# Attention in pairs of score tiles: one exponential, one rounding copy, one maximum and one remainder for two neighbouring tiles

**Profile.** How to read it: one execution, slowest core, us unless ns; L and a number is a source line. 1 busy time by engine, 2 the same in 40 slices (tenths; PEclk the granted TensorE clock), 3 DMA queues, 4 the chain that set the end, 5 groups by cost and what they waited for, 6 DMA issues and landing times.

```text
span 484.8 us, 7667 instructions; the slowest of 8 cores (477.4 to 484.8 us)
## 1 busy us (share of the span) xinstructions
PE 444.4 (92%) x1926; PEld 326.1 (67%) x1926; DVE 320.3 (66%) x504; ACT 253.5 (52%) x456; POOL 142.6 (29%) x113
## 2 busy tenths in 40 slices
PE   5876999998899998899996968999998999999997
PEld 4255167776577766677762636788887888888885
DVE  2351469989898987879889884745538665433433
ACT  0353128888788878587787836532213533333310
POOL 5158002451231346635456332131068000000000
PEclk9799599999899999899999879999999999999999
DMA  7778162343406163341513130652121244233102
GB/s 196 239 192 284 45 149 81 78 90 84 94 17 145 29 140 114 79 99 34 133 25 110 33 90 12 185 175 89 49 81 45 95 167 173 88 102 116 43 2 87
DMA packets 28538, 49.57 MB, mean 102 GB/s; under 512 B 6608, under 2 KB 6736, under 8 KB 28496
## 3 DMA queue, kind: packets, MB, share of 16 engines
q1 hardware_dynamic: 28496, 49.08, 36.1%
HBM read 29.92 MB, written 2.10 MB: 66 GB/s over the span
## 4 chain that ended last, share of the span: by engine, by line
PE 71%; DVE 11%; issue 6%; DMA 5%; ACT 4%; SPq 2%; DVEq 0%; ACTq 0%
PE ps L605 17%; PE ps L499 17%; PE ps L530 6%; PE ps L443 5%; PE ps L395 5%; PE ps L521 4%; PE ps L481 4%; PE ps L417 4%; PE ps L483 4%; DMA stack<-staging 3%; PE ps L453 3%; DVE p_lo L872 3%; DVE neg_max L911 2%; DMA wt_raw_attn<-wt_attn 2%; SPq L1202 1%
## 5 line engine op out<-in xcount | busy, mean ns | idle before, releaser
L1070 POOL TENSOR_TENSOR p_lo<-p_full,p_hi 128x512 fp32r<-128x512 f32 x48 | 69.2, 1443 | 151.3 <-ACT p_full L745 150.7
L911 DVE TENSOR_REDUCE neg_max<-ps 128x1 f32<-128x512 f32 x128 | 86.4, 682 | 32.2 <-PE ps L530 31.8
L738 ACT ACTIVATE p_hi<-ps 128x512 fp32r<-128x512 f32 x128 | 77.0, 602 | 36.8 <-PE ps L521 36.0
L605 PE MATMUL ps<-w_ring,p_hi 128*128 128x512 f32 x384 | 92.0, 389 | 1.3 <-DVE p_hi L1006 1.3
L605 PEld LDWEIGHTS ps<-w_ring,p_hi 128*128 128x128 f32 x384 | 72.0, 188 | 16.7 <-issue 1.7
L745 ACT ACTIVATE p_full<-ps 128x512 f32<-128x512 f32 x128 | 76.4, 597 | 0.0
L872 DVE TENSOR_TENSOR p_lo<-p_full,p_hi 128x512 fp32r<-128x512 f32 x80 | 66.3, 830 | 4.7 <-ACT p_full L745 4.6
L530 PE MATMUL ps<-stack 96*128 96x512 f32 x128 | 54.8, 433 | 9.0 <-DMA stack<-staging 4.9
L481 PE MATMUL ps<-p_hi,v_op 128*65 128x512 f32 x128 | 53.7, 420 | 9.1 <-DVE p_lo L872 7.3
L1004 DVE CAST p_hi<-p_full 128x512 fp32r<-128x512 f32 x32 | 15.6, 487 | 63.5 <-PE ps L605 59.6
L521 PE MATMUL ps<-stack 97*128 97x512 f32 x128 | 53.6, 419 | 1.1 <-DMA stack<-rows 0.6
(11 more groups left out here) (125 smaller groups left out, 551.8 us busy)
## 6 DMA issues: line engine op xcount, KB each, us to landing
raw<-w SPq DMA_DIRECT2D x64, 256.0 KB, 2.8
stack<-staging SPq DMA_DIRECT2D x96, 128.0 KB, 2.4
halves<-u_sb SPq DMA_DIRECT2D x56, 64.0 KB, 2.0
wt_raw_attn<-wt_attn SPq DMA_DIRECT2D x4, 512.0 KB, 10.4
wt_raw_ffn<-wt_ffn SPq DMA_DIRECT2D x4, 512.0 KB, 16.2
xz<-x_part SPq DMA_DIRECT2D x2, 1024.0 KB, 6.1
xz<-x_part SPq DMA_DIRECT2D x2, 512.0 KB, 5.7
w_raw_k<-wk SPq DMA_DIRECT2D x2, 512.0 KB, 13.0
```

Source lines behind the costliest of these rows:

```text
L605: last = pe.matmul(ACC[q][:], r(hid[:, 2 * (i % 2) + a, q * P:(q + 1) * P]), r(w2_ring[:, i % FRING, d, :]), start=(c == 0 and j == 0), st ...
L738: act.activation(r(p_hi[:, tau % 4, :]), ST[tau % 2][:], ACT.Exp, scale=SCALE)
L911: dve.tensor_reduce(neg_max[:, h // 2 % 2, h % 2, s:s + 1], S[tau % 2][:], AX.X, ALU.max, negate=True).then_inc(max_done, 1)
L1070: pool.tensor_tensor(r(p_lo[:, kt, :]), p_full[:, kt, :], p_hi[:, kt, :], ALU.subtract).then_inc(split_pool, 1)
```

**Starting point.**

| | us |
|---|---|
| median of 3 runs | 487.53 |
| lowest to highest | 484.07 to 488.24 |
| the profiled execution's own time | 486.31 |
| its span, slowest core (1) | 484.8 |
| spans of the other cores | 477.4 to 484.5 |

**Reference program.**

```python
def _modulate(x, shift, scale): return x * (1.0 + scale[:, None, :]) + shift[:, None, :]
shift_a, scale_a = jnp.split(t_emb @ wt_attn + bt_attn, 2, axis=-1)
xn = _modulate(_layernorm(x, ln1_w, ln1_b), shift_a, scale_a)
q, k, v = ...            # xn @ wq + bq and so on, 16 heads of 32
attn = softmax(einsum('bhqd,bhkd->bhqk', q, k) / sqrt(32), axis=-1)
out = einsum('bhqk,bhkd->bhqd', attn, v)
x = x + (out @ wo + bo)
xn = _modulate(_layernorm(x, ln2_w, ln2_b), shift_f, scale_f)
x = x + (gelu(xn @ w1 + b1) @ w2 + b2)
```

**Change tried.** The two ST banks become one tensor of two neighbouring banks, and so do the two S banks. At every even slot TensorE makes two ST tiles and two S tiles; ScalarE takes one exponential of the two ST banks into `p_full` and makes `p_hi` by a copy of `p_full` that rounds; VectorE takes the maxima of both S tiles in one reduction and the remainder of its share of a pair in one subtraction (both tiles, or the first, where GpSimd has the second). `attend` multiplies both tiles of a pair at the end of every odd slot. VectorE's subtraction stands two slots behind the pair's even slot, behind that slot's reduction. The semaphore `full_done` counts the exponentials, `exp_done` the copies, and both and `max_done` count pairs.

```diff
@@ -160,7 +160,9 @@
         def sem(name):
             return whole.enter_context(nc.semaphore(name))
 
-        ps = [whole.enter_context(nc.psum_tensor(f"ps{i}", [P, 512], F32)) for i in range(8)]
+        st_pair, s_pair = (whole.enter_context(nc.psum_tensor(f"{name}_pair", [P, 2, 512], F32)) for name in ("st", "s"))
+        ps = [pair[:, e, :] for pair in (st_pair, s_pair) for e in range(2)]
+        ps += [whole.enter_context(nc.psum_tensor(f"ps{i}", [P, 512], F32)) for i in range(4, 8)]
         ST, S, G, TR, U = ps[0:2], ps[2:4], ps[4:6], ps[6], ps[7]
         ACC, HB, TB = ps[0:4], ps[4:6], ps[6:8]
 
...
@@ -312,11 +314,10 @@
         def splits_on_pool(n):
             return n % SUB in POOL_KT[n // 64]
 
-        def tile_split(eng, n):
-
-            if n >= 0:
-                mine = splits_on_pool(n)
-                wait(eng, split_pool if mine else split_dve, sum(splits_on_pool(m) == mine for m in range(n + 1)))
+        def pair_split(eng, m):
+
+            wait(eng, split_dve, m + 1)
+            wait(eng, split_pool, sum(splits_on_pool(n) for n in range(2 * m + 2)))
 
         def unit_index(kind, b, n):
 
@@ -464,10 +465,10 @@
 
                 def attend(b, live, tau):
 
-                    rel, h, kt = lagging(tau, 3)
-                    if rel in live:
+                    rel, h, kt0 = lagging(tau, 3)
+                    for kt in (kt0, kt0 + 1) if rel in live else ():
                         n = 64 * (b + rel) + SUB * h + kt
-                        tile_split(pe, n)
+                        pair_split(pe, n // 2)
                         if n == 0:
                             wait(pe, mod_done, 2)
                         if kt == 0:
...
@@ -512,25 +513,23 @@
                         pe.wait_ge(head_ones_step, 4)
                     for tau in range(64):
                         t, s = tau // SUB, tau % SUB
-                        if 0 in live:
-
-                            n = 64 * b + tau
-                            wait(pe, exp_done, n - 1)
+                        if 0 in live and tau % 2 == 0:
+
+                            wait(pe, full_done, 32 * b + tau // 2)
                             if s == 0 and t % 2 == 0:
                                 wait(pe, neg_landed[t // 2 % 2], DMA * (4 * b + t // 4 + 1))
-                            pe.matmul(ST[tau % 2][:], r(stack[0:97, 1, t % RING, s * P:(s + 1) * P]),
-                                      r(stack[0:97, 0, t % RING, :]), start=True, stop=True).then_inc(st_ready, 1)
+                            for e in range(2):
+                                pe.matmul(ST[e][:], r(stack[0:97, 1, t % RING, (s + e) * P:(s + e + 1) * P]),
+                                          r(stack[0:97, 0, t % RING, :]), start=True, stop=True).then_inc(st_ready, 1)
                         rel, h = (t + 4) // NH, (t + 4) % NH
-                        if rel in live:
-
-                            m = 64 * (b + rel) + SUB * h + s
-                            wait(pe, max_done, m - 1)
+                        if rel in live and tau % 2 == 0:
+
+                            wait(pe, max_done, 32 * (b + rel) + (SUB * h + s) // 2)
                             if s == 0:
                                 wait(pe, stack_landed[h % RING], 3 * DMA * (2 * (b + rel) + h // RING + 1))
-                            pe.matmul(S[tau % 2][:], r(stack[0:96, 0, h % RING, s * P:(s + 1) * P]),
-                                      r(stack[0:96, 1, h % RING, :]), start=True, stop=True).then_inc(s_ready, 1)
-                        if s == 2:
-                            attend(b, live, tau)
+                            for e in range(2):
+                                pe.matmul(S[e][:], r(stack[0:96, 0, h % RING, (s + e) * P:(s + e + 1) * P]),
+                                          r(stack[0:96, 1, h % RING, :]), start=True, stop=True).then_inc(s_ready, 1)
                         for i, (_, rel, _, _) in enumerate(UNITS):
                             for part, slot in enumerate(unit_slots(b, i)):
                                 if slot == tau and rel in live:
...
@@ -564,7 +563,7 @@
                             condition(1, h, k)
                         if b == -1 and tau in T_TURN_AT:
                             turn_condition(1, T_TURN_AT[tau])
-                        if s != 2:
+                        if tau % 2:
                             attend(b, live, tau)
                         if b == NB - 1 and tau in UP_AT:
                             up(*UP_AT[tau])
...
@@ -612,12 +611,9 @@
 
                 for i in range(STEPS + 1):
                     if i == 0:
-                        attend(NB, {-1}, 0)
                         attend(NB, {-1}, 1)
                     if UP_AT[63][0] < i + 1 < STEPS:
                         up(i + 1)
-                    if i == 1:
-                        attend(NB, {-1}, 2)
                     if i:
                         down(i - 1)
                     if i == SPREAD_STEP:
@@ -730,20 +726,22 @@
                                 if f == 0:
                                     act.wait_ge(mod_done, 2)
                                 modulate_second(b + rel, f, f_bank(f))
-                        if 0 in live:
-
-                            n = 64 * b + tau
-                            wait(act, st_ready, n + 1)
-                            wait(act, av_done, n - 3)
-                            act.activation(r(p_hi[:, tau % 4, :]), ST[tau % 2][:], ACT.Exp, scale=SCALE)
+                        pair = slice(tau % 4, tau % 4 + 2)
+                        if 0 in live and tau % 2 == 0:
+
+                            m = 32 * b + tau // 2
+                            wait(act, st_ready, 2 * m + 2)
+                            pair_split(act, m - 2)
+                            act.activation(p_full[:, pair, :], st_pair[:], ACT.Exp, scale=SCALE).then_inc(full_done, 1)
                         if s == 2:
                             rel, h = (0, t - 1) if t >= 1 else (-1, NH - 1)
                             if rel in live:
                                 copy_u(b + rel, h)
-                        if 0 in live:
-
-                            act.activation(p_full[:, tau % 4, :], ST[tau % 2][:], ACT.Exp,
-                                           scale=SCALE).then_inc(exp_done, 1)
+                        if 0 in live and tau % 2 == 0:
+
+                            wait(act, full_done, m + 1)
+                            wait(act, av_done, 2 * m - 2)
+                            act.activation(r(p_hi[:, pair, :]), p_full[:, pair, :], ACT.Copy).then_inc(exp_done, 1)
                         if b == -1 and tau in T_COPY_AT:
                             copy_condition(1, T_COPY_AT[tau])
                         if b == -1 and tau in W_SPLIT_AT:
...
@@ -865,11 +863,12 @@
                         residual(bb, n, bank)
 
                 def split_probabilities(b, live, tau):
-                    rel, h, kt = lagging(tau, 1)
+                    rel, h, kt = lagging(tau, 2)
                     n = 64 * (b + rel) + SUB * h + kt
-                    if rel in live and not splits_on_pool(n):
-                        wait(dve, exp_done, n + 1)
-                        dve.tensor_tensor(r(p_lo[:, kt, :]), p_full[:, kt, :], p_hi[:, kt, :],
+                    if rel in live and tau % 2 == 0:
+                        mine = slice(kt, kt + 2 - splits_on_pool(n + 1))
+                        wait(dve, exp_done, n // 2 + 1)
+                        dve.tensor_tensor(r(p_lo[:, mine, :]), p_full[:, mine, :], p_hi[:, mine, :],
                                           ALU.subtract).then_inc(split_dve, 1)
 
                 def reciprocals(bb, g):
@@ -902,13 +901,13 @@
                             if evacuated_at(b, i) + 1 == tau and rel in live:
                                 evacuate(b, i)
                         rel, h = (t + 4) // NH, (t + 4) % NH
-                        if rel in live:
+                        if rel in live and tau % 2 == 0:
 
                             bb = b + rel
-                            wait(dve, s_ready, 64 * bb + SUB * h + s + 1)
+                            wait(dve, s_ready, 64 * bb + SUB * h + s + 2)
                             if s == 0 and h % 2 == 0:
                                 wait(dve, neg_turned, 8 * bb + h // 2 - 1)
-                            dve.tensor_reduce(neg_max[:, h // 2 % 2, h % 2, s:s + 1], S[tau % 2][:], AX.X,
+                            dve.tensor_reduce(neg_max[:, h // 2 % 2, h % 2, s:s + 2], s_pair[:], AX.X,
                                               ALU.max, negate=True).then_inc(max_done, 1)
                         split_probabilities(b, live, tau)
                         if 1 in live and b >= 0 and tau in (6, 8, 10, 12):
@@ -1066,7 +1065,7 @@
                     rel, h, kt = lagging(tau, 1)
                     n = 64 * (b + rel) + SUB * h + kt
                     if rel in live and splits_on_pool(n):
-                        wait(pool, exp_done, n + 1)
```

(13 more changed lines are left out.)

**Predicted.** The tensor engine was taken to bound the first attention pass, the vector engine close behind. First batch 38 us, second batch 8, less 10 for idle time and cheaper pairs: plus 36, 524 us, range 503 to 546.

**Outcome.**

| | before | after |
|---|---|---|
| median, us | 487.88 | 554.05 |
| lowest to highest, us | 484.07 to 488.72 | 552.21 to 554.44 |
| profiled execution: own time, us | 486.31 | 554.43 |
| its span, slowest core, us | 484.8 | 552.5 |

A forecast was written before the change was run, and what follows sets the result against it.

The forecast's parts named there:

- The direction and the mechanism: Whole kernel: slower, chance 0.87, because the product with V now stands one slot sooner after the vector engine's remainder.
- the ring: Loop between tensor and vector engines per pair: 4.7 us with a two-tile remainder, 4.2 where GpSimd takes one tile.
- the reduction was put at 1.25 us: Vector engine, merged maximum of two S tiles: estimated 1.25 us, at most two of today's 0.68 us.
- the hand-over from remainder to product: From the vector engine's remainder to the tensor engine's product with V: 0.1 us in the sum.
- the work of TensorE before: Tensor engine's own work around a pair: 14 matmuls, 3.26 us.
- the discount for idle time: Second batch counted at 8 of 23 us as the tensor engine already idles; 10 more off for idle time and cheaper pairs.
- 23 us for the twelve heads of the second batch: Second batch, 24 pairs with scores: 0.95 us each, 23 us, of which a third, 8, was counted.
- idle time and cheaper pairs: Taken off the sum: 10 us, for idle time that the kernel before has too and for the cheaper pairs.
- 38 was counted: First batch: 16 heads, each losing 1.45 + 0.95 us, 38 us in all.
- Slower matmuls after the new stalls could add more: Tensor engine after the new waits: slower matmuls might lengthen the time further; no size given.
- The way to a faster kernel that the prediction left open: Products never wait; 64 merged reductions and 16 merged remainders save some 0.12 us each: about 478 us; faster, chance 0.08.

**Why it became 66 us slower, and what the prediction had wrong.**

The main cause: the change moved the product with V to within one slot of the remainder that it needs, and left that remainder behind a reduction that itself waits for score matmuls which stand behind the previous product. TensorE and VectorE then wait for each other in every pair of tiles, in a ring: the time of a pair is the sum of the steps around it. TensorE's wait for remainders grew from 7.3 to 68.7 us. With the remainder moved ahead of the reduction, and nothing else, the kernel took 496.16 us instead of 554.05; with the product moved behind the next score matmuls instead, 488.71, against 486.5 for the kernel before in the same comparison.

- The direction and the mechanism were right. The prediction put the ring at 4.7 us for a pair whose remainder is of two tiles; the trace shows 4.87. With a remainder of one tile it said 4.2 (its own terms add up to 4.3); in the second batch, all of such pairs, most heads of two pairs took 8.5 to 8.8 us. Two terms were off and cancel in part: the reduction was put at 1.25 us and took 1.14 from start to start, and the hand-over from remainder to product, 0.1 us in the sum with no row behind it, was 0.36 (from 161.83 plus 1.22 to 163.41). It put the work of TensorE before at 3.26 us a pair; the first batch before took 106.2 us, 3.32 a pair.
- The step that failed is the end of the sum, the discount for idle time. Of 23 us for the twelve heads of the second batch only 8 were counted, "since the tensor engine already idles there", and 10 more were taken off for idle time and cheaper pairs. The stretch that showed TensorE idle, 250 to 290 us, holds mostly the last four heads, which have no score maxima and so no ring, and did not become longer. In the twelve heads before them TensorE had been busy 79.0 of 85 us (177 to 262 us). They lost 22.1 us, so the undiscounted 23 was right, in part by luck: a head took 7.1 us before, not the 6.5 of the sum, and 8.9 after, not 8.4. Those 25 us of discount were not there to be had.
- The first batch lost 46.4 us where 38 was counted. An ordinary head took 9.1 us and not the 8.9 of the ring, some 3 us in sixteen. The rest is for the most part the clock. "Slower matmuls after the new stalls could add more", the prediction said, and put no number to it. The granted clock was 0.93 and 0.95 in the two stretches against 0.98; by its two levels, a mean of 0.94 over 260 us means some 31 us at the lower one, against 8 before, and there products start 0.42 instead of 0.23 us apart. A round with two tiles then took 6.43 us instead of 4.87, and one with a single tile 5.66 instead of 4.3. Seven rounds of the first batch were wholly or in part at the lower level, five of them in or at the edges of the two heads of 11.8 and 11.7 us, where the granted clock was 0.74 (143.9 to 155.7 us) and 0.65 (211.3 to 223.0). Against rounds of the same kind at the higher level the seven took 0.3 to 1.6 us more each, some 7 us together. VectorE's other work lengthened the ring too, but less: in the round from 163.41 us, at the higher level, `attnT` and the reciprocals kept the reduction until 1.40 us after the first S matmul instead of 0.73, and the round took 0.6 us more than others of one tile. No run changed the clock alone.
- The way to a faster kernel that the prediction left open, merged operations that save 0.12 us each and a time of 478, did not come without the ring either: with the ring cut by the later product the kernel was at 488.71. The saving of a merge was read from durations, and these overlap: VectorE's instructions of 0.67 us start 0.60 us apart where they stand in a row, so that a merged reduction of 1.14 from start to start saves 0.06 (rows in the last part).

The Trainium skill, in its page "Perfetto Trace Analysis", section "Optimization Strategy", says of a gap that repeats on the engine that should be saturated that it can mean too little SBUF or PSUM for the next tile. Here the gap repeats and the order of two instructions made it: with no buffer added, moving one line took the wait from 68.7 to 11.8 us.

What stays open is why the kernel with the remainder moved first keeps 8 us of loss, and why with the product moved later the first batch alone stays 8 us longer than before. The traces show the exponential waiting for engines that still read the tile it overwrites, 18.8 us in the first and 15.4 in the second; that this is the cause was not tried. Nor were both cuts tried together.

**What to carry to other kernels.**

When two operations are merged into one for a pair, count again how many slots lie between a producer and its consumer on every engine: half as many turns make each step twice as coarse, and a distance of two slots can become none. Then follow the ring through each engine's program order, not only through the data: an independent instruction that stands ahead of the one that is needed, and waits, is part of the ring. And once the ring has been added up, do not take off for idle time that was read from another stretch.

**What the runs showed of the hardware.**

The duration of an instruction overstates what merging saves. VectorE of the kernel before, three instructions in a row (start, duration):

```profile
146.43 0.67 DVE L911 TENSOR_REDUCE neg_max<-ps 128x1 f32<-128x512 f32 x1
147.03 0.67 DVE L872 TENSOR_TENSOR p_lo<-p_full,p_hi 128x512 fp32r<-128x512 f32 x1
147.63 0.67 DVE L911 TENSOR_REDUCE neg_max<-ps 128x1 f32<-128x512 f32 x1
```

Each takes 0.67 us and the next begins after 0.60. In the kernel after, the reduction of both tiles at 160.69 us takes 1.23 us and the next instruction, the remainder of two tiles, begins at 161.83, after 1.14; the one behind it begins at 162.97, again after 1.14. By durations a merge saves 0.11 to 0.14 us, by starts 2 x 0.60 - 1.14 = 0.06 us: for 64 reductions and 16 remainders some 5 us of VectorE's time. The Trainium skill's page "VectorE: DVE Perf Modes", section "The TRN2 errata — SBUF-src ops pay a fixed extra latency per instruction", says that a single large tile pays the fixed latency once and many small tiles pay it for each. The trace agrees in kind: of the remainder, which reads SBUF, two single tiles take 1.20 us from start to start and one double tile 1.14, so that at tiles of 512 elements 0.06 us is left to be saved.
